# A transformer layer with ternary linears: the second linear in pairs of row tiles by seven products

### What is the reference?

```python
def bitlinear(x, W, b):
    w_scale = jnp.clip(jnp.mean(jnp.abs(W)), EPS, None)
    Wq = _ste(W, jnp.clip(jnp.round(W / w_scale), -1.0, 1.0) * w_scale)
    x_scale = jnp.clip(jnp.max(jnp.abs(x), axis=-1, keepdims=True), EPS, None)
    xq = _ste(x, jnp.clip(jnp.round(x * (QB / x_scale)), -QB - 1.0, QB) * (x_scale / QB))
    return jnp.einsum('bnd,hd->bnh', xq, Wq) + b
...
A = jax.nn.softmax(scores + mask, axis=2)
return jnp.einsum('bnm,bmd->bnd', A, encoding)
...
h = bitlinear(x, W1, b1)
h = jax.nn.gelu(h, approximate=False)
return bitlinear(h, W2, b2)
...
x = _layernorm(x + _L0_attn_ref(x, L0_attn_R), axis=-1)
x = _layernorm(x + _L0_ffn_ref(x, L0_ffn_W1, L0_ffn_b1, L0_ffn_W2, L0_ffn_b2), axis=-1)
```

### Which lines change?

Two row tiles, a and b, make the two row halves of a block of h; the hidden dimension and the output columns are halved too. Of the 2 by 2 by 2 block product the four results come out of seven products of half size, with sums of blocks: `S` of h (VectorE, f16), `T` of the weights (VectorE while the second weight is quantised, fp8, through device memory). All numbers stay small integers. The results are added from PSUM into the output tile in halves of 512 columns; `v12` keeps a partial sum. Fifteen pairs go this way, the last two tiles as before in halves of the columns. The bias of the second linear is added to the residual by a DMA that adds, and its matmuls and the transposes of the h scales go. With it, the output tile ring has 8 slots instead of 6.

```diff
+PRODUCTS = {
+    "P1": ("A11", "B11"),
+    "P2": ("A12", "B21"),
+    "P6": ("S2", "T2"),
+    "P7": ("S3", "T3"),
+    "P5": ("S1", "T1"),
+    "P3": ("S4", "B22"),
+    "P4": ("A22", "T4"),
+}
+PNAMES = list(PRODUCTS)
+READS = ["P1", "P2", "V", "Vy", "U", "Uy", "Uz", "P5", "P5b", "P3", "P4"]
...
+            def add_bias(i):
+                q.wait_ge(s_xq, i + 1)
+                q.dma_start(y1t(i % NY), b2b_i[:, :], accum_op=ALU.add).then_inc(s_yb[i % NY], 16)
...
+            def copy_first(r):
+                q.wait_ge(s_pr, pr[r, "P1"])
+                if r >= 1:
+                    q.wait_ge(s_rd, rd[r - 1, "Uz"])
+                q.copy(v12, pav[:, 512 * (r % 2):512 * (r % 2 + 1)]).then_inc(s_p1, 1)
...
+            def w_sum(j):
+                k = (j - 32) // 2
+                b11, b12 = (w8((32 + 2 * k) % 3)[:, 512 * n:512 * (n + 1)] for n in range(2))
+                b21, b22 = (w8((33 + 2 * k) % 3)[:, 512 * n:512 * (n + 1)] for n in range(2))
+                t1, t2, t3, t4 = (t_stage(k, n, 1).bitcast(F8) for n in range(4))
+                if j % 2 == 0:
+                    if k < 2:
+                        v.wait_ge(s_wabs, 64)
+                    else:
+                        v.wait_ge(s_tst[k % 2], 16 * (k // 2))
+                    v.tensor_tensor(t1, b12, b11, ALU.subtract, saturate=False).then_inc(own.up(), 1)
+                    return
+                v.tensor_tensor(t3, b22, b12, ALU.subtract, saturate=False).then_inc(own.up(), 1)
+                v.wait_ge(own.sem, own.n)
+                v.tensor_tensor(t2, t3, b11, ALU.add, saturate=False).then_inc(own.up(), 1)
+                v.wait_ge(own.sem, own.n)
+                v.tensor_tensor(t4, b21, t2, ALU.subtract, saturate=False).then_inc(s_T, 1)
...
+            def add_part(i, hf, count, part, last, done):
+                y = y1t(i % NY)[:, 512 * hf:512 * (hf + 1)]
+                j = 2 * (i % 2) + hf
+                v.wait_ge(s_pr, count)
+                v.wait_ge(s_yb[i % NY], 16 * (i // NY + 1))
+                v.wait_ge(s_rd, done - 1)
+                v.scalar_tensor_tensor(y, part, s2c[:, i % 4:i % 4 + 1], y, ALU.mult, ALU.add,
+                                       accum_out=rowsB[:, j:j + 1] if last else None).then_inc(s_rd, 1)
...
+            def read_part(r, name):
+                product = {"V": "P6", "U": "P7"}.get(name[0], name[:2])
+                part = pav_half((r + PNAMES.index(product)) % 2)
+                if name in ("V", "U"):
+                    v.wait_ge(s_pr, pr[r, product])
+                    v.wait_ge(s_p1, r + 1)
+                    v.wait_ge(s_rd, rd[r, name] - 1)
+                    v.tensor_tensor(v12, part, v12, ALU.add).then_inc(s_rd, 1)
+                    return
+                tile, hf = {"P1": (0, 0), "P2": (0, 0), "Vy": (0, 1), "Uy": (1, 0), "Uz": (1, 1),
+                            "P5": (0, 1), "P5b": (1, 1), "P3": (0, 1), "P4": (1, 0)}[name]
+                add_part(2 * r + tile, hf, pr[r, product], v12 if name[0] in "VU" else part,
+                         name in ("P2", "P5b", "P3", "P4"), rd[r, name])
...
+            def h_sum(r, n):
+                a, b = hq_fm(0), hq_fm(1)
+                if n == 1:
+                    v.wait_ge(s_tc, tc.index["h", 2 * r + 1, 3] + 1)
+                    if r >= 1:
+                        v.wait_ge(s_pr, pr[r - 1, "P3"])
+                    v.tensor_tensor(S_fm(1), b[:, 0:2048], b[:, 2048:4096], ALU.add).then_inc(s_S, 1)
+                elif n == 2:
+                    v.wait_ge(s_S, 4 * r + 1)
+                    v.tensor_tensor(S_fm(2), S_fm(1), a[:, 0:2048], ALU.subtract).then_inc(s_S, 1)
+                elif n == 3:
+                    v.tensor_tensor(S_fm(3), a[:, 0:2048], b[:, 0:2048], ALU.subtract).then_inc(s_S, 1)
+                else:
+                    v.wait_ge(s_S, 4 * r + 2)
+                    v.tensor_tensor(S_fm(4), a[:, 2048:4096], S_fm(2), ALU.subtract).then_inc(s_S, 1)
...
+            for p in range(NP + 2):
+                a, b, r = 2 * p, 2 * p + 1, p - 1
+                win = 0 <= r < NW
+                plain = r == NW
+                if r >= 1:
+                    epi_b(2 * r - 1)
+                if a < NT:
+                    red(a, 0)
+                    red(a, 1)
+                if p >= 1 and b < NT:
+                    xprep_a(b)
+                if a < NT:
+                    red(a, 2)
+                if p >= 1 and b < NT:
+                    xprep_b(b)
+                if a < NT:
+                    red(a, 3)
+                if p >= 2:
+                    final(2 * p - 4)
+                    final(2 * p - 3)
+                if win:
+                    read_part(r, "P1")
+                    read_part(r, "P2")
+                if plain:
+                    add_part(2 * r, 0, pr[2 * r, 0], pav_half(0), True, rd[2 * r, 0])
+                    add_part(2 * r, 1, pr[2 * r, 1], pav_half(1), True, rd[2 * r, 1])
+                    epi_a(2 * r, rd[2 * r, 1])
+                if a + 2 < NT:
+                    ysum(a + 2)
+                if a < NT:
+                    red(a, 4)
+                if win:
+                    h_sum(r, 1)
+                if a < NT:
+                    red(a, 5)
+                    if a + 2 < NT:
+                        variance(a + 2)
+                if win:
+                    h_sum(r, 2)
+                if a < NT:
+                    red(a, 6)
+                if win:
+                    h_sum(r, 3)
+                if a < NT:
+                    red(a, 7)
+                    quant_h(a)
+                if win:
+                    h_sum(r, 4)
+                if win:
+                    for name in READS[2:7]:
+                        read_part(r, name)
+                if b < NT:
+                    red(b, 0)
+                    red(b, 1)
+                if a + 2 < NT:
+                    xprep_a(a + 2)
+                if b < NT:
+                    red(b, 2)
+                if a + 2 < NT:
+                    xprep_b(a + 2)
+                if b < NT:
+                    red(b, 3)
+                if win:
+                    read_part(r, "P5")
+                    read_part(r, "P5b")
+                    read_part(r, "P3")
+                    epi_a(2 * r, rd[r, "P3"])
+                if b + 2 < NT:
+                    ysum(b + 2)
+                if b < NT:
+                    red(b, 4)
+                    red(b, 5)
+                    if win:
+                        epi_b(2 * r)
+                    if b + 2 < NT:
+                        variance(b + 2)
+                    red(b, 6)
+                    red(b, 7)
+                    quant_h(b)
+                if win:
+                    read_part(r, "P4")
+                    epi_a(2 * r + 1, rd[r, "P4"])
...
+            def product(r, name):
+                fa, fb = PRODUCTS[name]
+                k = PNAMES.index(name)
+                half = (r + k) % 2
+                p = pav[:, 512 * half:512 * (half + 1)]
+                if name == "P6":
+                    t.wait_ge(s_p1, r + 1)
+                    t.wait_ge(s_rd, rd[r, "P1"])
+                elif k >= 2:
+                    t.wait_ge(s_rd, rd[r, {"P7": "P2", "P5": "V", "P3": "U", "P4": "P5b"}[name]])
+                elif r >= 1:
+                    t.wait_ge(s_rd, rd[r - 1, {"P1": "P3", "P2": "P4"}[name]])
+                else:
+                    t.wait_ge(s_avfree, NT)
+                if fa[0] == "S":
+                    t.wait_ge(s_S, 4 * r + int(fa[1]))
+                if r == 0 and fb[0] == "T":
+                    t.wait_ge(s_tld[int(fb[1]) - 1], 16 * 4)
+                for c in range(16):
+                    if fa[0] == "A" and c % 8 == 0:
+                        t.wait_ge(s_tc, tc.index["h", 2 * r + int(fa[1]) - 1, 2 * (int(fa[2]) - 1) + c // 8] + 1)
+                    if r == 0 and fb[0] == "B" and c % 4 == 0:
+                        t.wait_ge(s_w2[4 * (int(fb[1]) - 1) + c // 4], 16)
+                    mm = t.matmul(p, factor_a(fa, c), factor_b(fb, c), start=(c == 0),
+                                  stop=(c == 15))
+                mm.then_inc(s_pr, 1)
...
+            for p in range(1, NP + 1):
+                a, b, r = 2 * p, 2 * p + 1, p - 1
+                if p < NP:
+                    product(r, "P1")
+                    mm1(a, 0)
+                    product(r, "P2")
+                    mm1(a, 1)
+                    product(r, "P6")
+                    product(r, "P7")
+                    mm1(b, 0)
+                    product(r, "P5")
+                    product(r, "P3")
+                    mm1(b, 1)
+                    product(r, "P4")
+            mm2(NT - 2)
+            for sup in range(8):
+                transp_behind(NT, sup)
+            mm2(NT - 1)
```

More of the change, by code:

```diff
@@ L29 @@
 LASTG = NT - 4
-NY = 6
+NY = 8
+NP = NT // 2
+NW = NP - 1
 NB = 6
@@ L206, in build_nc @@
         s_y1ld = [sem(f"s_y1ld{j}") for j in range(NY)]
```

(186 more changed lines are left out.)

171 lines of the change are left out of this document (68 added, 103 removed).

### What does the profiler show before the change?

One profiled execution on the slowest core, in us unless ns is written; L12 is line 12 of the kernel. 1 busy time (PEld: TensorE's weight loads), 2 busy tenths in 40 slices (PEclk: granted clock), 3 DMA queues, 4 the chain that ended last, 5 costly groups with the idle time before them and its releaser, 6 DMA issues.

```text
span 1659.3 us, 25458 instructions; the slowest of 8 cores (1647.7 to 1659.3 us)
## 1 busy us (share of the span) xinstructions
PE 1593.2 (96%) x8340; PEld 761.2 (46%) x8340; DVE 812.8 (49%) x1868; ACT 667.9 (40%) x1144; POOL 159.5 (10%) x270
## 2 busy tenths in 40 slices
PE   6988999999999999799999999999999999999995
PEld 3444455545445454344444444444444444444442
DVE  1322344444346553445555655556555555565542
ACT  1245554535323324343434334334343343433431
POOL 3111100100000000001010110101101001010000
PEclk9989999999999999999999999999999999999998
DMA  9956465675236466211121121111211112111000
GB/s 147 211 152 177 134 201 178 210 212 186 77 110 194 129 229 209 89 39 64 39 77 39 39 77 39 60 55 39 77 39 51 65 39 77 39 50 41 14 26 26
DMA packets 54929, 163.99 MB, mean 99 GB/s; under 512 B 6480, under 2 KB 14672, under 8 KB 54800
## 3 DMA queue, kind: packets, MB, share of 16 engines
q0 software_dynamic: 29024, 95.17, 19.6%
q1 hardware_dynamic: 21168, 50.41, 10.4%
q10 hardware_dynamic: 4608, 16.78, 2.5%
HBM read 130.88 MB, written 41.94 MB: 104 GB/s over the span
## 4 chain that ended last, share of the span: by engine, by line
PE 88%; DMA 7%; issue 1%; ACT 1%; DVE 1%; POOL 1%; ACTq 0%; DVEq 0%; POOLq 0%
PE pav L1160 27%; PE bank L1141 26%; PE pav L1079 12%; PE bank L1051 12%; PE bank L1035 5%; DMA med<-w1t 3%; DMA big<-enc 3%; PE bank L1109 2%; PE bank L1012 2%; PE bank L1133 1%; PE pav L1164 1%; ACT junk L584 0%; DVE stats L862 0%; PE bank L1000 0%; DMA med<-enc 0%
## 5 line engine op out<-in xcount | busy, mean ns | idle before, releaser
L1141 PE MATMUL bank<-big,med 128*128 128x512 fp8e4 x2048 | 477.7, 382 | 0.0
L1160 PE MATMUL pav<-big,med 128*128 128x512 fp8e4 x2048 | 453.8, 380 | 0.0
L686 ACT ACTIVATE big<-bank,stats 128x512 f32<-128x512 f32 x256 | 176.4, 690 | 554.9 <-PE bank L1141 547.6
L1160 PEld LDWEIGHTS pav<-big,med 128*128 128x128 bf16 x2048 | 199.4, 98 | 235.8 <-issue 2.4
L1141 PEld LDWEIGHTS bank<-big,med 128*128 128x128 bf16 x2048 | 195.0, 98 | 222.9 <-issue 26.3
L862 DVE TENSOR_REDUCE stats<-big 128x1 f32<-128x512 f32 x256 | 174.8, 686 | 185.0 <-ACT big L686 184.6
L1051 PE MATMUL bank<-big,med 128*128 128x512 bf16 (+3 forms) x1152 | 251.9, 364 | 1.4 <-DVE med L742 1.4
L1079 PE MATMUL pav<-big,med 128*128 128x512 bf16 x1056 | 233.9, 380 | 1.4 <-ACT med L599 1.4
L612 ACT CAST med<-bank 128x1024 bf16<-128x1024 int8 x160 | 161.8, 1013 | 8.1 <-PE bank L1109 6.9
L1079 PEld LDWEIGHTS pav<-big,med 128*128 128x128 bf16 x1056 | 103.0, 98 | 122.7 <-issue 3.4
L1051 PEld LDWEIGHTS bank<-big,med 128*128 128x128 bf16 x1152 | 107.5, 98 | 103.9 <-issue 4.5
(11 more groups left out here) (100 smaller groups left out, 1109.2 us busy)
## 6 DMA issues: line engine op xcount, KB each, us to landing
y1pre_h<-med ACTq DMA_DIRECT2D x32, 512.0 KB, 5.3
med<-w1t SPq DMA_DIRECT2D x32, 512.0 KB, 6.0
med<-w1t POOLq DMA_DIRECT2D x32, 512.0 KB, 5.0
med<-w2t POOLq DMA_DIRECT2D x32, 512.0 KB, 5.8
med<-w2t SPq DMA_DIRECT2D x32, 512.0 KB, 4.4
med<-y1pre_h POOLq DMA_DIRECT2D x32, 512.0 KB, 3.6
med<-enc POOLq DMA_DIRECT2D x32, 512.0 KB, 4.5
out<-med POOLq DMA_DIRECT2D x32, 512.0 KB, 3.0
```

Of the source, the lines that this page charges most:

```text
L686: q.activation(hbig(sup), bank[pf.slot[i, sup]][:, :], AF.Gelu, scale=s1c[:, i % 2:i % 2 + 1]).then_inc(s_g, 1)
L1141: mm = t.matmul(bank[pf.slot[i, sup]][:, :], xf[:, 128 * d:128 * (d + 1)], w1tb(d)[:, 512 * sup:512 * (sup + 1)], start=False, stop=(d == 7))
L1160: t.matmul(pav[:, 512 * hf:512 * (hf + 1)], hf_[:, 128 * c:128 * (c + 1)], w2tb(c)[:, 512 * hf:512 * (hf + 1)], start=(c == 0), stop=False)
```

### How long did it take before?

| | |
|---|---|
| median of 3 | 1660.17 us |
| profiled execution: its own time, its span | 1660.86 us, 1659.3 us |
| TensorE matmul busy | 1593.2 us (96%) |
| VectorE busy | 812.8 us (49%) |
| ScalarE busy | 667.9 us (40%) |
| GpSimd busy | 159.5 us (10%) |
| chain that ended last | PE 88%, DMA 7% |
| of it the second linear (L1160), the first (L1141) | 27%, 26% |
| core spans | 1647.7 to 1659.3 us |

### Did it help?

Run time went up by 1.8%.

The changed kernel is slower: the ratio to the kernel before is 1.0181, with a 95% interval of 1.0161 to 1.0200.

What follows compares the result with a forecast made beforehand. The prediction took TensorE to set the pace in the linears, with VectorE's ordered chain to S2 holding it up: 1660 - 59 + 52 + 10 = 1663, with a little for the clock 1664 us, range 1632 to 1695.

Steps and rivals of the forecast that it cites:

- S1 and S2 at half rate: Linears: the case that VectorE's sums S1 and S2 run at half the assumed rate (1.2 us each); 1695 us in all.
- The saving: Second linear: a pair falls from 128 matmuls to 112, without bias matmuls and scale transposes; about 59 us less TensorE.
- The wait for S2: Linears: VectorE's chain to S2 takes 20.5 us, TensorE reaches P6 after 16.8; about 3.7 us a pair, 52 us back.
- The pair: Linears: a pair of row tiles takes 58.0 us, all TensorE, before the change and some 57.8 us after.
- The clock: Whole kernel: a little added for a clock that may fall at TensorE's waits, from 1663 to 1664 us.
- The weight sums: Attention: 64 sums, 44 us, join quantisations with 29 us of load waiting; they end 12 us later, about 10 reach the linears.
- the strongest way to the other side: VectorE's chain is 2 us a pair shorter and the weight sums hide in load waiting: near 1625 us; faster side 0.38.

### Why was the prediction right and where it was off?

The forecast was slower, 1664 us, in a range of 1632 to 1695 us; the kernel took about 1690 us, ratio 1.0181 (1.0161 to 1.0200). Side and range held; the loss was forecast at 4 us and is 30. That the range held is in part luck: its upper end, 1695 us, was the price of S1 and S2 at half rate, and that did not happen.

The main cause: the seven products save TensorE some 59 us, and VectorE, in its fixed order, gives back more, in two places, both shown by removal. First, in the linears, the sum S2 comes at the end of a long VectorE chain, and TensorE waited 44.5 us for it, 3.2 us in 14 pairs, with a clock that fell behind 10 of these waits: 16 us more. That alone eats the saving. Moving the other work behind S2 brought the kernel from 1690 to 1641.0 us, below the kernel before. Second, the 64 weight sums in attention: leaving them out alone brought it to 1662.5 us.

- The saving. Taken as 59 us from 240 matmuls, the bias matmuls and the transposes of scales. It was right: on core 0 the linears went from 989.2 to 992.3 us while TensorE's waits in them rose from 11.9 to 57.6 us and what the clock took from 11.9 to 28.1 us, so 45.7 + 16.2 - 3.1, about 59 us, were saved. The same sum for the kernel with nothing ahead of S2 gives 59 too.
- The wait for S2. Forecast at 3.7 us in fourteen pairs, 52 us; measured 3.2 us in fourteen pairs, 44.5 us. The mechanism and its size were read rightly from program order and row durations. In a pair of the kernel after, the first gelu starts at 1038.91 us and S2 ends at 1059.31: 20.4 us against a forecast 20.5; TensorE was through with what stands ahead of P6 at 1055.87, 17.0 us after that gelu against 16.8. The parts that the forecast named come to only about 19 of its 20.5 us; the variance of the tile after next, which stands between S1 and S2, was not named. S1 and S2 took 1.23 us for 2048 elements against a forecast 1.2. By the Trainium skill, "VectorE: DVE Perf Modes", the perf-mode tier table, a two-source sum of bf16 data in SBUF runs at twice the rate of f32; the trace agrees: 1226 ns for 2048 elements of the 16-bit types here, and the fp8 sums, 692 ns for 512, do not have that rate.
- The pair. That a pair took 58.0 us was wrong: 58 us was the length of the window asked for, not the distance between two pairs. The products' read per tile, 30 of them from 755.7 to 1622.7 us on the slowest core before, gives 29.9 us a tile, 59.8 a pair. After, S2 comes every 60.4 us (15 of them, 754.4 to 1599.7 us). So the step that a pair would take 57.8 instead of 58.0 us failed in both its numbers; it did no harm, since saving and wait were summed apart.
- The clock. It was given about 1 us. It cost 16 in the linears: behind a wait of 3.59 us the two products took 8.75 instead of 7.07 us, and when the waits shrank to at most 1.6 us the mean clock of core 0 rose from 0.970 to 0.982 though the f16 operands stayed. This is one of the two terms that were mis-sized.
- The weight sums. The forecast let 44 us of sums hide for the most part in VectorE's 29 us of waiting for loads, so that the last quantisation ends 12 us later and about 10 us reach the linears. On core 0 it ended 29 us later (4 of them from before the sums), and the sums cost about 27 us (24.5 us of attention in the mean of the eight cores). This is the other mis-sized term, and the step that failed is that the sums would fill the waiting for loads: on core 0, 22.0 of 26.8 us of it were still there. They filled VectorE's waits for TensorE's scores instead (23.0 us before, 0.7 after), and TensorE, which had not waited for VectorE there before, waited 14.7 us. Why the waiting for loads stayed was not run apart: a load goes out only after stores of earlier slices, and every second of those stands behind the sums, so by the order of the program the loads move back with them. Counted from the product of the 24th tile of attention on core 0, 20.2 us were lost until that of the 29th and 8.7 us in the three tiles behind, where VectorE waits for the first input loads of the linears.
- The price of the strongest way to the other side, a chain 2 us a pair shorter and hidden sums, was 1625 us. The run with a chain 2.2 us shorter, but with the sums, took 1646.1 us, and without the sums and with nothing ahead of S2 it was 1615.3.

The terms again: 59 forecast and 59 saved; 52 forecast and 44.5 waited (45.7 with all of TensorE's waits in the linears); 10 and 27 in attention; 1 and 16 for the clock. The two misses, 17 and 15 us, went the same way, and less the 6 us of the wait they are the 26 us between 1664 and 1690.

### What carries over to other kernels?

When matmuls are traded for sums on another engine, follow the one operand that the next product waits for back through the engine's fixed order, and put everything it doesn't need behind it: here that order alone was worth 49 us, more than the 30 us by which the change had lost. Work added to an engine with idle time does not go into the idle time that one picks: here it went mostly where the engine had stood ready for TensorE, and TensorE then waited for it. And a pair's or a tile's period is read from the distance between two equal rows, never from a window's length.

### What did the runs show of the hardware?

- Equal waits of TensorE did not cost the same: behind one of 3.59 us the clock went to 1.2 GHz for a while and 32 matmuls took 8.75 us, behind one of 3.58 us a pair later it stayed at 2.4 GHz and they took 7.07. Of 13 waits of 3.2 to 3.6 us on core 0 the clock fell behind 10; of 13 waits of 1.2 to 1.6 us, in the run with nothing ahead of S2, behind none.
- f16 stationary operands against fp8 moving ones went at the pace of bf16: 3.62 us for 16 matmuls of 512 columns with either.
- 32 adding DMAs of 512 KB, 7.7 us from issue to landing in the median, caused no wait of TensorE that the profile shows.
